# Attention denominators inverted by token, as 128x16 values, in place of reciprocals of whole rows

## The chip, the cores and the metric

One Trainium2 chip, all 8 cores. Each core computes one of 8 sequences of 512 tokens and 128 features; nothing passes between cores. The metric is the device time in microseconds of the slowest core.

## What is computed

A block in three steps, each with a residual: half of a feed-forward layer with 8 experts of which each token uses two (FFN1), an attention whose softmax is replaced by a second-order expansion, and half of the same feed-forward layer again (FFN2).

```
x = x + 0.5 * ffn(layernorm(x))
x = x + attn(layernorm(x))
x = x + 0.5 * ffn(layernorm(x))

# attn: 8 heads of 16
q, k = second_taylor_expansion(q), second_taylor_expansion(k)
kv_state = einsum('bhnd,bhne->bhde', k, v)
k_sum = sum(k, axis=2)
den = einsum('bhnd,bhd->bhn', q, k_sum)
out = einsum('bhnd,bhde->bhne', q, kv_state) / max(den, EPS)[..., None]
return out.reshape(b, n, h * dh) @ w_out
```

There is one denominator for each head and token, so 8 x 512 values in a core.

## The kernel before

It is written by hand for the five engines: each has a list of instructions in a fixed order, and semaphores tie them. Tokens lie in 4 chunks of 128 (TC), and attention works on two halves of 256 tokens (g = 0 and 1; HC = 2 chunks each, TH = 256). Features lie in the partitions, tokens in the columns, from the normalised rows (transposed by PE) up to the projection.

Both feed-forward layers are run in units (`ffn` on each engine): in unit u, PE multiplies by the first weights (`mm1`, L789 to L794, each as three products of rounded parts), ACT rounds (`round_h`, L594), DVE takes the rest (`split_h`, L1136), and three units later PE multiplies by the second weights (`mm2`, L768 to L770). `misc` puts other work of PE between the `mm1` and the `mm2` of a unit; `before_split` and `after_split` do the same on DVE.

Attention of a half: `query_forms(g, p)`, p from 0 to 4, makes the expanded queries two at a time into one of two PSUM banks (z), and ACT's `square` (L688) moves them to SBUF. A query form waits until the square of the one two before it is done. `heads_sums` (L1000, L1006) multiplies the expanded queries with the summed keys and values. Its product has the 8 heads of 16 in the 128 partitions. For the outputs (`heads_out`, bank N) that is the numerator; for the denominators (`heads_den`, banks DEN and Q, one chunk of 128 tokens each) every one of the 16 rows of a head holds the same value, so the same number is there 16 times. `invert_den` (DVE) floors them (L1307) and takes the reciprocal of all 128x128 (L1309), once for each chunk. `divide` (L1315) multiplies the numerator in PSUM by it; `project` (L1028) multiplies with the output weights, and `add_attention` (L1279) adds to x. Statistics, the power on POOL (L470), normalised rows (L1195) and their transposes (L850) follow, and FFN2 starts on that half.

Half 0 is done before FFN2. PE's order there is `heads_den(0)`, `heads_out(0)`, `query_forms(1, 1)`, `project(0)`, `query_forms(1, 2)` to `(1, 4)`, transposes. Half 1 is done inside FFN2: `heads_den(1)` in unit 1, `heads_out(1)` in unit 2, `project(1)` in unit 5, the transposes of its rows in unit 7; DVE does `invert_den` in units 1 and 2, `divide(1)` at the start of unit 4 and the addition in unit 5. In unit 3 PE transposes the experts' gates of half 0 (L882), and in unit 4 `gate_rows` spreads two of them over the bank Q (L924), which it may write once the denominators there are read.

Of the kernel before, what the change touches and what calls it, by code (L numbers as in the profile page):

```python
# [32 lines left out]
ALU = mybir.AluOpType  # L33
# [149 lines left out]
def macaron(nc, x_d, gamma_d, wq_d, wkv_d, wo_d, gw_d, gb_d, w1_d, b1_d, w2_d, b2_d, out_d):  # L183
    with ExitStack() as ctx:
# [6 lines left out]
        def sem(name):  # L191
            return ctx.enter_context(nc.semaphore(name))
# [57 lines left out]
        def place(where, *shape):  # L250
            size = 1
            for n in shape:
                size *= n
            used[where] += size
            return room[where][:, used[where] - size:used[where]]
# [9 lines left out]

        numA, denA = (place("stage", HEADS, NP, DH).rearrange("p (h a e) -> p h a e", h=HEADS, a=NP) for _ in range(2))
        numB, denB = (place("stage", HG, NQ, DH).rearrange("p (k j e) -> p k j e", k=HG, j=NQ) for _ in range(2))
        den, rden, onT = (place("stage", TH) for _ in range(3))


        z = pb("z", [P, 2, CU, TH])
# [14 lines left out]
        kvT = N[:, 0:HG * FF].rearrange("p (k f) -> p k f", k=HG)  # L286
        kvA_p = DEN[:, 0:HG * P].rearrange("p (h e) -> p h e", h=HEADS)
        kvB_p = Q[:, 0, 0:HG * QUAD].rearrange("p (k e) -> p k e", k=HG)
        den_c = [DEN[:, 0:P], Q[:, 0, 0:P]]
        M_tok = M[:, 0:TH].rearrange("p (c d) -> p c d", c=HC)  # L290
        Q_tok = Q[:, 0, :].rearrange("p (c d) -> p c d", c=HC)

# [36 lines left out]
        phk_step, phk_dve, phk_pool = sem("phk_step"), sem("phk_dve"), sem("phk_pool")  # L329
        kvT_full, kvs_ready, kvA_full, kvB_full, kvA_ready, kvB_ready = (  # L330
            sem(n) for n in ("kvT_full", "kvs_ready", "kvA_full", "kvB_full", "kvA_ready", "kvB_ready"))
        den_full, out_full, den_floored, den_ready, on_ready = (
            sem(n) for n in ("den_full", "out_full", "den_floored", "den_ready", "on_ready"))

        parts = [(w, e) for e in range(E) for w in (1, 2)]
        part_hi = [w1h[:, e, :] if w == 1 else w2h[:, e, :, :].rearrange("p k d -> p (k d)") for w, e in parts]
# [253 lines left out]
        def _(act):  # L590
# [17 lines left out]
            def round_xT(o):  # L608
# [2 lines left out]
                src = N if o == LN1 + 1 else M  # L611
                act.activation(hi[:, half(o % NH)], src[:, 0:TH], ACT.Copy).then_inc(xT_hi, 1)

            def exps(r):
                act.wait_ge(shifted, r + 1)
                act.activation(ex[:, route_chunks(r), :], lg[:, route_chunks(r), :], ACT.Exp).then_inc(exp_done, 1)
# [82 lines left out]
            def ffn(f):  # L699
                for u in range(UNITS + LAG + 1):  # L700
                    if f == FFN1:
                        for n in range(PARTS):
                            if HI_UNIT.get(n) == u:
                                round_part(n)
                    if u < UNITS:
                        round_h(f * UNITS + u)
                    for i, q in enumerate(PAIRS):
                        if ffn_of(q) == f and PAIR_UNITS[i] == u:
                            copy_rows(i)
                    if f == FFN1:  # L710
                        if u == 0:
                            round_xT(LN1 + 1)
                        if u == 3:
                            exps(0)
                        if u == 7:
                            copy_gT(0)
                        if u == 17:
                            act.wait_ge(bias_ready, 1)
                        if u in SCALE_UNITS:
                            scale_weights(SCALE_UNITS.index(u))  # L720
                        if u in ROUND_UNITS:
                            round_weights(ROUND_UNITS.index(u))
                        if u == 30:
                            round_xT(LN_ATTN)
                        if u in (32, 33):
                            copy_kv(0, u - 32)
                            place_kv(u - 32)
                    else:
                        if u == 0:
                            exps(1)  # L730
                        if u == 3:
                            copy_gT(1)
                        if u == 7:
                            round_xT(LN2 + 1)
                        if u == 9:
                            exps(2)
                        if u == 13:
                            copy_gT(2)
# [17 lines left out]
            round_xT(LN_ATTN + 1)  # L756
            place_kvA()
            square(0, 4)
            for p in range(QCH // 2 - 1):
                square(1, p)  # L760
            round_xT(LN2)
            square(1, QCH // 2 - 1)
# [3 lines left out]
        def _(pe):  # L766
# [143 lines left out]
            def gate_rows(i):  # L910

                q = PAIRS[i]
                pe.wait_ge(gT_ready, route_of(q) + 1)
                if i == 0:
                    pe.wait_ge(w_lo[6], 1)
                    pe.wait_ge(pick_ready, 1)
                    pe.matmul(Q_bank, pick[:, ORDER[q][1], :], gTs[:, :], start=True, stop=True).then_inc(row_full, 1)
                else:
                    if i == 1:
                        pe.wait_ge(den_floored, TC)  # L920
                    else:
                        pe.wait_ge(row_ready, i)
                    for n in range(2):
                        mm = pe.matmul(Q[:, n, :], pick[:, ORDER[q + n][1], :], gTs[:, tokens(q)], start=(n == 0), stop=(n == 1))  # L924
                    mm.then_inc(row_full, 1)
# [83 lines left out]

            def heads_den(g):  # L1010

                need(pe, den_floored, g * HC)
                for c in range(HC):
                    if c == 1:

                        pe.wait_ge(kvB_ready, 2)
                    tok = slice(g * TH + c * P, g * TH + (c + 1) * P)
                    heads_sums(g, den_c[c], denA, denB, tok).then_inc(den_full, 1)

            def heads_out(g):  # L1020
                pe.wait_ge(kvB_ready, 2)
                need(pe, on_ready, g)
                heads_sums(g, N[:, 0:TH], numA, numB, half(g)).then_inc(out_full, 1)

            def project(g):
# [16 lines left out]
            def misc(f, u):  # L1042
                if f == FFN1:
                    for e in range(1, E):
                        if PROJECT_UNIT[e] == u:
                            project_weights(e)
                for i, q in enumerate(PAIRS):
                    if ffn_of(q) == f and PAIR_UNITS[i] == u:
                        gate_rows(i)
                if f == FFN1:  # L1050
                    if u == 0:
                        transpose_xn(LN1 + 1)
                    if u == 2:
                        logits(0)
                    if u == 7:
                        transpose_gates(0)
                    if u == 18:
                        centre_weights()
                    if u == 28:
                        transpose_sum(0)  # L1060
                    if u == 30:
                        transpose_xn(LN_ATTN)
                    if u == 32:
                        keys_values(0)
                else:
                    if u == 0:
                        logits(1)
                    if u == 1:
                        heads_den(1)
                    if u == 2:  # L1070
                        heads_out(1)
                    if u == 3:
                        transpose_gates(1)
                    if u == 5:
                        pe.wait_ge(gT_plain, 2)
                        project(1)
                    if u == 7:
                        transpose_xn(LN2 + 1)
                    if u == 8:
                        logits(2)  # L1080
                    if u == 13:
                        transpose_gates(2)
# [29 lines left out]
            transpose_kv()  # L1112
            query_forms(1, 0)
            heads_den(0)
            heads_out(0)
            query_forms(1, 1)
            pe.wait_ge(wo_loaded, 16)
            project(0)
            for p in range(2, QCH // 2):
                query_forms(1, p)  # L1120
            transpose_xn(LN2)
            keep_busy(3)
# [7 lines left out]
        def _(dve):  # L1130
# [169 lines left out]
                    dve.tensor_tensor(t, src.unsqueeze(2).to_broadcast([P, HG, NQ, DH]), mask,  # L1300
                                      ALU.mult).then_inc(kvB_ready, 1)

            def invert_den(t):
                c = t % HC
                part = slice(c * P, (c + 1) * P)
                dve.wait_ge(den_full, t + 1)
                dve.tensor_scalar(den[:, part], den_c[c], 2 * DEN_EPS, None, ALU.max).then_inc(den_floored, 1)  # L1307
                dve.wait_ge(den_floored, t + 1)
                dve.reciprocal(rden[:, part], den[:, part]).then_inc(den_ready, 1)  # L1309

            def divide(g):
                dve.wait_ge(out_full, g + 1)
                dve.wait_ge(den_ready, (g + 1) * HC)
                need(dve, res_full, RES_ATTN + g)
                dve.tensor_tensor(onT, N[:, 0:TH], rden, ALU.mult).then_inc(on_ready, 1)  # L1315

            def ffn(f):
                for u in range(UNITS + LAG + 2):
# [22 lines left out]
            def before_split(f, u):  # L1341
# [11 lines left out]
                else:  # L1353
# [10 lines left out]
                        second_expert(2)  # L1364
                    if u == 11:
                        gate_values(2)
                    if u == 4:
                        divide(1)

            def after_split(f, u):  # L1370
                if f == FFN1:
# [24 lines left out]
                    if u == 34:  # L1396
                        key_features(0, 0)
                else:
                    if u in (1, 2):
                        invert_den(HC + u - 1)  # L1400
                    if u == 5:
                        add_attention(1)
                        statistics(LN2 + 1)
# [39 lines left out]
            split_xT(LN_ATTN + 1)  # L1443
            place_kvB()
            invert_den(0)
            invert_den(1)
            divide(0)
            add_attention(0)
            statistics(LN2)
# [37 lines left out]
```

## Time and profile before

| | us |
|---|---|
| median of 3 runs | 148.79 |
| profiled execution | 148.6 |
| its span, slowest core | 146.9 |
| spans of the 8 cores | 145.7 to 146.9 |

The profile is one execution on the slowest core. In it PE is busy for 95% of the span, DVE for 67%, ACT for 47% and POOL for 33%. The chain that ended last is 74% PE and 8% DVE. A busy share is an average over stages, so the two places that the change touches have to be read in the timeline: the time between 80 and 89 us, where half 0 of the attention ends and FFN2 opens, and 90 to 104 us, where half 1 is done between FFN2's units. PEld is PE's weight loads, which run ahead of and beside the matmuls; their starts give the order in which PE takes up its work.

### The profile page before, as it was taken

What the parts mean: (1) busy time and instruction counts of PE and PEld (TensorE: products, weight loads), DVE (VectorE), ACT (ScalarE), POOL (GpSimd) and SP (SyncE); (2) the same over time, 40 slices, a digit from 0 to 9 for tenths busy, and PEclk for the clock granted to TensorE, in tenths of its full rate; (3) what the DMA queues carried; (4) which work ended last, traced back from release to release, by engine and by line L of the source; (5) the groups of instructions that cost most, each with busy time, mean ns of one, the idle gap of its engine ahead of it and who ended that gap; (6) DMA issues with size and microseconds to landing.
All of it is one profiled execution on the core that took longest, in us unless ns stands there. A gap on an engine that the chain in (4) does not pass through costs nothing.

```text
span 146.9 us, 2886 instructions; the slowest of 8 cores (145.7 to 146.9 us)
## 1 busy us (share of the span) xinstructions
PE 138.9 (95%) x1052; PEld 119.3 (81%) x1052; DVE 98.5 (67%) x253; ACT 69.7 (47%) x140; POOL 47.9 (33%) x73
## 2 busy tenths in 40 slices
PE   6999999999999999699979989999799999999992
PEld 6787977777789999698847578689699998888992
DVE  2648896575876766944594754997689747566562
ACT  3037658776754753344755044363343544344410
POOL 7406223346296393316750010000322024032030
PEclk9999999999999999999999999999999999999999
DMA  3669995184012442110000000001100037400602
GB/s 115 56 201 211 252 289 185 36 180 34 4 40 11 36 63 51 25 36 0 0 4 0 4 0 0 7 2 26 46 4 0 2 72 129 91 15 21 36 0 71
DMA packets 10119, 8.65 MB, mean 59 GB/s; under 512 B 1458, under 2 KB 8306, under 8 KB 10106
## 3 DMA queue, kind: packets, MB, share of 16 engines
q1 hardware_dynamic: 9962, 8.22, 27.3%
q10 hardware_dynamic: 144, 0.26, 0.6%
q8 instruction: 8, 0.13, 0.4%
q14 instruction: 5, 0.04, 0.1%
HBM read 8.16 MB, written 0.29 MB: 58 GB/s over the span
## 4 chain that ended last, share of the span: by engine, by line
PE 74%; issue 12%; DVE 8%; POOL 2%; ACT 2%; DVEq 0%; POOLq 0%; ACTq 0%
PE z L789 6%; PE z L794 6%; PE z L790 6%; PE y L770 6%; PE y L769 6%; PE y L768 6%; PE N L768 3%; PE y L1087 3%; PE N L770 3%; PE N L769 3%; PE DEN L794 3%; PE DEN L789 3%; PE DEN L790 3%; PE Q L900 3%; POOL rstd L470 2%
## 5 line engine op out<-in xcount | busy, mean ns | idle before, releaser
L594 ACT ACTIVATE hh<-z 128x512 fp32r<-128x512 f32 x46 | 27.5, 598 | 34.7 <-PE z L794 34.4
L1136 DVE SCALAR_TENSOR_TENSOR hl<-z,hh 128x512 fp32r<-128x512 f32 x46 | 31.6, 688 | 18.0 <-ACT hh L594 17.5
L524 POOL TENSOR_TENSOR acc<-acc,gy 128x256 f32<-128x256 f32 (+1 forms) x18 | 16.7, 930 | 42.7 <-DVE gy L1160 42.7
L768 PE MATMUL y<-hh,w2h 128*128 128x256 f32 (+1 forms) x72 | 24.3, 337 | 0.0
L789 PE MATMUL z<-xTh,w1h 128*128 128x256 f32 (+1 forms) x76 | 22.4, 313 | 0.3 <-DVE w1l L1267 0.3
L769 PE MATMUL y<-hl,w2h 128*128 128x256 f32 (+1 forms) x72 | 21.9, 304 | 0.0
L770 PE MATMUL y<-hh,w2l 128*128 128x256 f32 (+1 forms) x72 | 21.9, 304 | 0.0
L790 PE MATMUL z<-xTh,w1l 128*128 128x256 f32 (+1 forms) x76 | 21.6, 303 | 0.0
L794 PE MATMUL z<-xTl,w1h 128*128 128x256 f32 (+1 forms) x76 | 18.1, 303 | 0.0
L1136 DVE SCALAR_TENSOR_TENSOR hl<-DEN,hh 128x512 fp32r<-128x512 f32 x18 | 12.4, 690 | 7.8 <-ACT hh L594 7.6
L594 ACT ACTIVATE hh<-DEN 128x512 fp32r<-128x512 f32 x18 | 10.8, 598 | 11.5 <-PE DEN L794 11.3
L789 PEld LDWEIGHTS z<-xTh,w1h 128*128 128x128 f32 x76 | 14.3, 188 | 1.9 <-issue 0.6
L516 POOL TENSOR_TENSOR w2l<-stage,w2h 128x512 fp32r<-128x512 f32 x8 | 10.3, 1293 | 16.4 <-ACT w2h L640 16.4
L470 POOL TENSOR_TENSOR rstd<-var,mhalf 128x2 f32<-128x2 f32 x6 | 4.4, 726 | 32.7 <-DVE var L1186 28.3
L768 PEld LDWEIGHTS y<-hh,w2h 128*128 128x128 f32 x72 | 13.5, 188 | 1.8 <-issue 0.7
L769 PEld LDWEIGHTS y<-hl,w2h 128*128 128x128 f32 x72 | 13.6, 189 | 1.7 <-issue 1.2
L790 PEld LDWEIGHTS z<-xTh,w1l 128*128 128x128 f32 x76 | 14.3, 189 | 0.7
L770 PEld LDWEIGHTS y<-hh,w2l 128*128 128x128 f32 x72 | 13.5, 188 | 0.7
L794 PEld LDWEIGHTS z<-xTl,w1h 128*128 128x128 f32 x76 | 12.1, 189 | 0.7
L768 PE MATMUL N<-hh,w2h 128*128 128x256 f32 (+1 forms) x32 | 10.8, 336 | 0.0
L769 PE MATMUL N<-hl,w2h 128*128 128x256 f32 (+1 forms) x32 | 9.8, 307 | 0.0
L770 PE MATMUL N<-hh,w2l 128*128 128x256 f32 (+1 forms) x32 | 9.8, 307 | 0.0
(226 smaller groups left out, 283.9 us busy)
## 6 DMA issues: line engine op xcount, KB each, us to landing
stage<-in_w SPq DMA_DIRECT2D x15, 256.0 KB, 6.2
gate<-gates_dr SPq DMA_DIRECT2D x14, 128.0 KB, 4.6
gate<-gates_dr SPq DMA_DIRECT2D x6, 256.0 KB, 5.6
stage<-in_w ACTq DMA_DIRECT2D x1, 256.0 KB, 3.5
x<-in_x SPq DMA_DIRECT2D x2, 128.0 KB, 3.6
out<-x SPq DMA_DIRECT2D x2, 128.0 KB, 1.7
phq<-in_wkv SPq DMA_DIRECT2D x1, 128.0 KB, 6.2
phq<-in_wq SPq DMA_DIRECT2D x1, 64.0 KB, 6.6
```

What stands on the lines that cost most here:

```text
L470: pool.tensor_tensor(rstd[:, chunks(o % NH)], var[:, chunks(o % NH)], mhalf[:, :], ALU.pow).then_inc(rstd_ready, 1)
L516: pool.tensor_tensor(part_lo[n][rows], stage[rows, n, :], part_hi[n][rows].bitcast(F32), ALU.subtract).then_inc(w_lo[n], 1)
L524: pool.tensor_tensor(acc[:, tokens(q)], acc[:, tokens(q)], gy[:, q % 2, 0:width(q)], ALU.add).then_inc(acc_done, 1)
L594: act.activation(hh[:, v % RING, :], z_of(v), ACT.Relu).then_inc(h_hi, 1)
L768: pe.matmul(out, a_hi, b_hi, start=start, stop=False)
L769: pe.matmul(out, a_hi, b_lo, start=False, stop=False)
L770: return pe.matmul(out, a_lo, b_hi, start=False, stop=stop)
L789: pe.matmul(out[:, cc * w:(cc + 1) * w], w1h[:, e, col], x_hi, start=(cc == 0), stop=False)
L790: pe.matmul(out[:, cc * w:(cc + 1) * w], w1l[:, e, col], x_hi, start=False, stop=False)
L794: mm = pe.matmul(out[:, cc * w:(cc + 1) * w], w1h[:, e, col], x_lo, start=False, stop=(cc == len(cols) - 1))
L900: mm = pe.matmul(projected(e), less_last[:, :], stage[:, 2 * e, :], start=True, stop=(e >= COLUMN_EXPERTS))
L1136: dve.scalar_tensor_tensor(hl[:, v % RING, :], z_of(v), 0.0, hh[:, v % RING, :].bitcast(F32), ALU.max, ALU.subtract).then_inc(h_lo, 1)
```

## The change

The denominators of a half are now one group of 256 columns in the bank DEN. ACT copies them to SBUF (`copy_den`), PE transposes the two chunks into the bank Q (`transpose_den`), so that tokens lie in the partitions. There DVE reads one of every 16 equal columns, floors 128x16 values and takes their reciprocal, and a copy repeats each 16 times again (`invert_den`). PE multiplies these with the identity, which transposes them back, into the other half of the bank Q (`spread_rden`). ACT copies the numerators to SBUF (`copy_out`), as the division now has its other operand in PSUM. Every wide floor and reciprocal is gone. In half 0 `query_forms(1, 1)` stands between the denominators and their transposes, and `query_forms(1, 2)` between the spread and the projection; in FFN2 the transposes are in unit 2 ahead of `heads_out(1)`, the spread in unit 3 ahead of the gates' transposes, DVE's inversion in unit 2 and its division in unit 3, each behind the split of its unit. `gate_rows` in unit 4 waits for the division.

```diff
@@ -265,7 +265,8 @@
 
         numA, denA = (place("stage", HEADS, NP, DH).rearrange("p (h a e) -> p h a e", h=HEADS, a=NP) for _ in range(2))
         numB, denB = (place("stage", HG, NQ, DH).rearrange("p (k j e) -> p k j e", k=HG, j=NQ) for _ in range(2))
-        den, rden, onT = (place("stage", TH) for _ in range(3))
+        den, rden, onT, out_s = (place("stage", TH) for _ in range(4))
+        den_t, rden_t = (place("stage", HC, HEADS).rearrange("p (c h) -> p c h", c=HC) for _ in range(2))
 
 
         z = pb("z", [P, 2, CU, TH])
@@ -286,7 +287,8 @@
         kvT = N[:, 0:HG * FF].rearrange("p (k f) -> p k f", k=HG)
         kvA_p = DEN[:, 0:HG * P].rearrange("p (h e) -> p h e", h=HEADS)
         kvB_p = Q[:, 0, 0:HG * QUAD].rearrange("p (k e) -> p k e", k=HG)
-        den_c = [DEN[:, 0:P], Q[:, 0, 0:P]]
+        den_p = DEN[:, 0:TH]
+        denT_p = Q[:, 0, :].rearrange("p (c h e) -> p c h e", c=HC, h=HEADS)
         M_tok = M[:, 0:TH].rearrange("p (c d) -> p c d", c=HC)
         Q_tok = Q[:, 0, :].rearrange("p (c d) -> p c d", c=HC)
 
@@ -329,8 +331,8 @@
         phk_step, phk_dve, phk_pool = sem("phk_step"), sem("phk_dve"), sem("phk_pool")
         kvT_full, kvs_ready, kvA_full, kvB_full, kvA_ready, kvB_ready = (
             sem(n) for n in ("kvT_full", "kvs_ready", "kvA_full", "kvB_full", "kvA_ready", "kvB_ready"))
-        den_full, out_full, den_floored, den_ready, on_ready = (
-            sem(n) for n in ("den_full", "out_full", "den_floored", "den_ready", "on_ready"))
+        den_full, den_copied, denT_full, out_full, den_floored, den_inverted, den_ready, rden_spread, out_copied, on_ready = (
+            sem(n) for n in ("den_full", "den_copied", "denT_full", "out_full", "den_floored", "den_inverted", "den_ready", "rden_spread", "out_copied", "on_ready"))
 
         parts = [(w, e) for e in range(E) for w in (1, 2)]
         part_hi = [w1h[:, e, :] if w == 1 else w2h[:, e, :, :].rearrange("p k d -> p (k d)") for w, e in parts]
@@ -610,6 +612,15 @@
                 hi = nTh if LN_ATTN <= o < LN2 else xTh
                 src = N if o == LN1 + 1 else M
                 act.activation(hi[:, half(o % NH)], src[:, 0:TH], ACT.Copy).then_inc(xT_hi, 1)
+
+            def copy_den(g):
+                act.wait_ge(den_full, g + 1)
+                act.activation(den, den_p, ACT.Copy).then_inc(den_copied, 1)
+
+            def copy_out(g):
+                act.wait_ge(out_full, g + 1)
+                need(act, on_ready, g)
+                act.activation(out_s, N[:, 0:TH], ACT.Copy).then_inc(out_copied, 1)
 
             def exps(r):
                 act.wait_ge(shifted, r + 1)
@@ -726,6 +737,10 @@
                             copy_kv(0, u - 32)
                             place_kv(u - 32)
                     else:
+                        if u == 1:
+                            copy_den(1)
+                        if u == 2:
+                            copy_out(1)
                         if u == 0:
                             exps(1)
                         if u == 3:
@@ -756,7 +771,10 @@
             round_xT(LN_ATTN + 1)
             place_kvA()
             square(0, 4)
-            for p in range(QCH // 2 - 1):
+            copy_den(0)
+            square(1, 0)
+            copy_out(0)
+            for p in range(1, QCH // 2 - 1):
                 square(1, p)
             round_xT(LN2)
             square(1, QCH // 2 - 1)
@@ -917,7 +935,7 @@
                     pe.matmul(Q_bank, pick[:, ORDER[q][1], :], gTs[:, :], start=True, stop=True).then_inc(row_full, 1)
                 else:
                     if i == 1:
-                        pe.wait_ge(den_floored, TC)
+                        pe.wait_ge(on_ready, NH)
                     else:
                         pe.wait_ge(row_ready, i)
                     for n in range(2):
@@ -1009,17 +1027,27 @@
 
             def heads_den(g):
 
-                need(pe, den_floored, g * HC)
+                need(pe, den_copied, g)
+                heads_sums(g, den_p, denA, denB, half(g)).then_inc(den_full, 1)
+
+            def transpose_den(g):
+
+                pe.wait_ge(den_copied, g + 1)
+                pe.wait_ge(kvB_ready, 2)
                 for c in range(HC):
-                    if c == 1:
-
-                        pe.wait_ge(kvB_ready, 2)
-                    tok = slice(g * TH + c * P, g * TH + (c + 1) * P)
-                    heads_sums(g, den_c[c], denA, denB, tok).then_inc(den_full, 1)
+                    mm = pe.transpose(Q[:, 0, c * P:(c + 1) * P], den[:, c * P:(c + 1) * P], ident[:, :])
+                mm.then_inc(denT_full, 1)
+
+            def spread_rden(g):
+
+                pe.wait_ge(den_ready, g + 1)
+                for c in range(HC):
+                    mm = pe.matmul(Q[:, 1, c * P:(c + 1) * P], rden[:, c * P:(c + 1) * P], ident[:, :], start=(c == 0), stop=(c == HC - 1))
+                mm.then_inc(rden_spread, 1)
 
             def heads_out(g):
                 pe.wait_ge(kvB_ready, 2)
-                need(pe, on_ready, g)
+                need(pe, out_copied, g)
                 heads_sums(g, N[:, 0:TH], numA, numB, half(g)).then_inc(out_full, 1)
 
             def project(g):
@@ -1068,8 +1096,10 @@
                     if u == 1:
                         heads_den(1)
                     if u == 2:
+                        transpose_den(1)
                         heads_out(1)
                     if u == 3:
+                        spread_rden(1)
                         transpose_gates(1)
                     if u == 5:
                         pe.wait_ge(gT_plain, 2)
@@ -1112,11 +1142,14 @@
             transpose_kv()
             query_forms(1, 0)
             heads_den(0)
+            query_forms(1, 1)
+            transpose_den(0)
             heads_out(0)
-            query_forms(1, 1)
+            spread_rden(0)
+            query_forms(1, 2)
             pe.wait_ge(wo_loaded, 16)
             project(0)
-            for p in range(2, QCH // 2):
+            for p in range(3, QCH // 2):
                 query_forms(1, p)
             transpose_xn(LN2)
             keep_busy(3)
@@ -1300,19 +1333,20 @@
                     dve.tensor_tensor(t, src.unsqueeze(2).to_broadcast([P, HG, NQ, DH]), mask,
                                       ALU.mult).then_inc(kvB_ready, 1)
 
-            def invert_den(t):
-                c = t % HC
-                part = slice(c * P, (c + 1) * P)
-                dve.wait_ge(den_full, t + 1)
-                dve.tensor_scalar(den[:, part], den_c[c], 2 * DEN_EPS, None, ALU.max).then_inc(den_floored, 1)
-                dve.wait_ge(den_floored, t + 1)
-                dve.reciprocal(rden[:, part], den[:, part]).then_inc(den_ready, 1)
+            def invert_den(g):
+                dve.wait_ge(denT_full, g + 1)
+                dve.tensor_scalar(den_t, denT_p[:, :, :, 0], 2 * DEN_EPS, None, ALU.max).then_inc(den_floored, 1)
+                dve.wait_ge(den_floored, g + 1)
+                dve.reciprocal(rden_t, den_t).then_inc(den_inverted, 1)
+                dve.wait_ge(den_inverted, g + 1)
+                dve.tensor_copy(rden.rearrange("p (c h e) -> p c h e", c=HC, h=HEADS),
+                                rden_t.unsqueeze(3).to_broadcast([P, HC, HEADS, DH])).then_inc(den_ready, 1)
 
             def divide(g):
-                dve.wait_ge(out_full, g + 1)
-                dve.wait_ge(den_ready, (g + 1) * HC)
+                dve.wait_ge(out_copied, g + 1)
+                dve.wait_ge(rden_spread, g + 1)
                 need(dve, res_full, RES_ATTN + g)
-                dve.tensor_tensor(onT, N[:, 0:TH], rden, ALU.mult).then_inc(on_ready, 1)
+                dve.tensor_tensor(onT, out_s, Q[:, 1, :], ALU.mult).then_inc(on_ready, 1)
 
             def ffn(f):
                 for u in range(UNITS + LAG + 2):
@@ -1364,8 +1398,6 @@
                         second_expert(2)
                     if u == 11:
                         gate_values(2)
-                    if u == 4:
-                        divide(1)
 
             def after_split(f, u):
                 if f == FFN1:
@@ -1396,8 +1428,10 @@
                     if u == 34:
                         key_features(0, 0)
                 else:
-                    if u in (1, 2):
-                        invert_den(HC + u - 1)
+                    if u == 2:
+                        invert_den(1)
+                    if u == 3:
+                        divide(1)
                     if u == 5:
                         add_attention(1)
                         statistics(LN2 + 1)
@@ -1443,7 +1477,6 @@
             split_xT(LN_ATTN + 1)
             place_kvB()
             invert_den(0)
-            invert_den(1)
             divide(0)
             add_attention(0)
             statistics(LN2)
```

## Rows read from the trace of the kernel before

**Rows 1.** The page, part 1: busy time and share of PE and the others.

```profile
PE 138.9 (95%) x1052; PEld 119.3 (81%) x1052; DVE 98.5 (67%) x253; ACT 69.7 (47%) x140; POOL 47.9 (33%) x73
```

**Rows 2.** Waits of PE: us in total, times, longest.

```profile
PE M L850 <- DVE xn L1195: 1.5, 2, 0.9
```

**Rows 3.** The chain of waits, end of half 0's attention: start, us, what.

```profile
...
84.45 0.46 PE M L1028 x4
84.93 0.43 DVE x L1279
...
```

**Rows 4.** Timeline 80 to 89: start, us, what, count [idle before].

```profile
80.00 0.38 PEld L1000 LDWEIGHTS DEN<-phq,stage 128*32 128x32 f32 x16
...
81.89 0.59 PEld L1000 LDWEIGHTS N<-phq,stage 128*32 128x32 f32 x16 [0.17 <-issue]
...
82.89 0.65 PE L1006 MATMUL N<-phq,stage 128*64 128x256 f32 x4
83.47 0.19 PEld L768 LDWEIGHTS z<-nTh,wu_h 128*128 128x128 f32 x1 [0.39 <-issue]
...
83.59 0.42 DVE L1315 TENSOR_TENSOR stage<-N,stage 128x256 f32<-128x256 f32 x1
...
84.17 0.53 PEld L1028 LDWEIGHTS M<-wo,stage 128*128 128x128 f32 x4
...
84.62 0.19 PEld L768 LDWEIGHTS z<-nTh,wu_h 128*128 128x128 f32 x1
...
87.82 0.20 PEld L850 LDWEIGHTS M<-ident,xn 128*128 128x128 f32 x2 [0.77 <-DVE xn L1195]
...
88.30 0.38 ACT L612 ACTIVATE xTh<-M 128x256 fp32r<-128x256 f32 x1 [1.36 <-PE M L850]
```

**Rows 5.** The same view, 90.8 to 100.7: half 1, inside FFN2.

```profile
90.86 0.38 PEld L1000 LDWEIGHTS DEN<-phq,stage 128*32 128x32 f32 x16
...
92.74 0.19 PEld L789 LDWEIGHTS z<-xTh,w1h 128*128 128x128 f32 x1 [0.17 <-issue]
...
93.64 0.59 PEld L1000 LDWEIGHTS N<-phq,stage 128*32 128x32 f32 x16
...
93.94 0.28 DVE L1307 TENSOR_SCALAR stage<-DEN 128x128 f32<-128x128 f32 x1
...
95.12 0.11 DVE L1250 TENSOR_TENSOR second<-rank,red 128x16 f32<-128x16 f32 x1
...
95.22 0.19 PEld L789 LDWEIGHTS z<-xTh,w1h 128*128 128x128 f32 x1 [0.39 <-issue]
...
95.99 0.68 DVE L1136 SCALAR_TENSOR_TENSOR hl<-z,hh 128x512 fp32r<-128x512 f32 x1
...
96.13 0.40 PE L882 MATMUL M<-ident,gates_hl 128*40 128x128 f32 x2
...
96.59 0.28 DVE L1307 TENSOR_SCALAR stage<-Q 128x128 f32<-128x128 f32 x1
...
100.61 0.69 DVE L1136 SCALAR_TENSOR_TENSOR hl<-z,hh 128x512 fp32r<-128x512 f32 x1 [0.82 <-ACT hh L594]
```

**Rows 6.** Groups of DVE by form: count, busy us, mean ns, idle before.

```profile
L1309 DVE RECIPROCAL stage<-stage 128x128 f32<-128x128 f32 x4 | 3.8, 953 | 0.1
...
L1442 DVE COPY stage<-N 128x320 f32<-128x320 f32 x1 | 0.5, 491 | 0.4 <-PE N L977 0.4
...
L1213 DVE TENSOR_REDUCE lg<-M 128x16 f32<-128x32 f32 x2 | 0.4, 181 | 0.0
...
L1243 DVE RECIPROCAL rcp<-total 128x2 f32<-128x2 f32 x2 | 0.3, 158 | 0.0
...
L1381 DVE TENSOR_SCALAR centre<-ident 128x128 f32<-128x128 f32 x1 | 0.2, 218 | 0.0
```

**Rows 7.** Granted clock in tenths (page, part 2), and PE's longest idle.

```profile
PEclk9999999999999999999999999999999999999999
...
62.20 0.44 PE L850 MATMUL M<-ident,xa 128*128 128x128 f32 x2 [1.15 <-DVE xa L1195]
```

## The prediction

> **What bounds the kernel now.** The page's first part comes first: the matrix engine (PE) is busy for nearly the whole span [rows 1], so anything that adds to its order of work, or makes it wait, is a candidate to show in the end. The list of PE's waits comes second: the largest entry is for the normalised rows of the feed-forward layer behind the attention, once for each half of the tokens, 0.9 us at the most [rows 2]. The chain of waits comes third. Around the end of the first half's attention it runs through the projection on PE and then VectorE's (DVE's) addition to x [rows 3]: the reader is to see that the chain stands on PE up to the projection, not on the reciprocals, and that after it everything hangs on how early the projection is done. Last, the timelines of the two places where the change acts: half 0, before the second feed-forward layer (FFN2) opens [rows 4], and half 1, inside units 1 to 4 of FFN2 [rows 5]. In the second PE's rows follow each other without a gap: there PE alone sets the pace. The groups of DVE give prices [rows 6].
>
> **Half 0, step by step.** I follow PE by the starts of its weight loads. Today: denominators in two halves of 128 tokens from 80.00 to 81.89, sums of the outputs 81.89 to 83.47 (1.58), one query form 83.47 to 84.17 (0.70), and at 84.17 the projection, which found its input ready: the division ran from 83.59 for 0.42 [rows 4]. The four reciprocals of 0.95 [rows 6] (two per half) lay behind these matmuls and cost the path nothing, so making them small gains nothing there.
>
> In the new order the denominators of 256 tokens are one group of the same form as the outputs', 1.58: 80.00 to 81.58. The query form (1,1) stands next and ends at 82.28. Meanwhile ScalarE (ACT) copies the sums: the last matmul ends 0.07 after the next load starts (82.89 + 0.65 against 83.47), 0.05 of handoff as in 83.54 to 83.59, 0.38 for a 128x256 copy [rows 4], so 82.08. The wait that is added to the transposes is therefore met in time. Behind the copy on ACT stands the square (1,0), which nothing needs before the query form (1,2). Two transposes of 128x128 take 0.20 of PE, and their result can be read 0.48 after their start (87.82 to 88.30) [rows 4]: PE goes on at 82.48, DVE starts at 82.76.
>
> DVE's three new operations: the floor is a short read from PSUM, 0.18, with its handoff 0.21. A reciprocal is 0.16 for 2 elements and 0.95 for 128, so by a straight line about 0.25 for 16, with handoff 0.28 (bounds 0.16 and 0.95). The spread copy of 256 elements from SBUF has no row of its own: 0.22 for 128 elements out of SBUF and 0.49 for 320 out of PSUM are the bounds; I take 0.32, nearer to the one with the same memory, with handoff 0.35 [rows 6]. Together 0.84, done at 83.60. PE's sums of the outputs cover this: 82.48 to 84.06. Were they shorter, the cover would be gone at 0.46 less.
>
> Then the spread through the identity: four instructions of a full 128x128 fp32 product, as the projection has; 0.45 of PE (84.17 to 84.62), and DVE could go on 0.76 after their start (84.17 to 84.93) [rows 3, 4]. So 84.06 to 84.51 on PE, DVE at 84.82. ACT's copy of the outputs is done at 84.56 (84.06 + 0.07 + 0.05 + 0.38) and not the last to come; square (1,1) waits behind it, and query form (1,3) waits for that square, with time to spare. The division, 0.42, ends at 85.24 and PE sees it at 85.29. Query form (1,2), moved ahead of the projection, ends at 85.21, so it is hidden under the division. The projection starts at 85.29 in place of 84.17: **+1.12**. All behind it (addition, statistics, rows, transposes, opening of FFN2) keeps its length, as it hangs on the projection [rows 3], and the two query forms that remain fit before the transposes at 87.82 [rows 4].
>
> **Half 1.** PE's pieces today: denominators 90.86 to 92.74 (1.88), unit 2's products 0.90, outputs 93.64 to 95.22 (1.58), unit 3's products 0.91 [rows 5]. New: denominators 1.58 (-0.30), transposes +0.20, spread +0.45. On DVE the first reciprocal goes: gate values start at 93.94, where the floor stands today, take 0.87 (95.12 to 95.99), the split of unit 2 takes 0.60 more (95.99 to 96.59) [rows 5]; the new inversion is queued behind these and starts at 95.41, ends at 96.25, and is seen by PE at 96.30. PE comes to the spread at 90.86 + 1.58 + 0.90 + 0.20 + 1.58 + 0.91 = 96.03 and waits **0.27**. Queued behind it on PE are the gates' transposes, the second product of unit 0 and unit 4's, so all of FFN2 pays. Half 1: -0.30 + 0.20 + 0.45 + 0.27 = **+0.62**. ACT's copies stand behind the roundings of units 1 and 2 and before that of the next unit, whose product PE issues later anyway. The gates' rows now wait for the division instead of the floor: it stands behind the split of unit 3, which DVE ends about 1.4 after unit 3's products, so near 97.5, and ends near 98.0, while PE comes there after the spread, the transposes and a second and a first product, near 98.4. That wait costs nothing, but 0.4 more would show. No DMA is issued or removed; the gates' store and loads on SP only follow ACT's copy of the gates, in the same place.
>
> **Sum.** 1.12 + 0.62 = 1.74. The profiled execution took 148.6 us (its span is 146.9, with 1.7 around it), so 150.3; the median of the runs shown, 148.79, lies 0.2 above it: 150.5. Bounds: with a spread that costs PE as little as the transposes (0.20, ready after 0.48) and the cheap ends on DVE (0.65 for three), half 0 is +0.84 and half 1 +0.18, together 1.0; with the dear ends (1.71 for three), half 0 is +1.58 and half 1 +1.49, together 3.1. So 149.8 to 151.9.
>
> **The rivals.**
> (a) The dear end: the small reciprocal, or the copy that reads one value 16 times, costs as the wide rows do. Then DVE's chain, not PE, sets both halves: 151.9. For it: no row shows either shape. Against: every 16-element row of DVE is short.
> (b) The relief counts. DVE gives up 2.5 us in units 1 to 3 of FFN2 (two floors and two reciprocals of half 1), and if it is late there, the addition for half 1 comes sooner and PE's last wait for rows, 0.9 [rows 2], goes; with no wait at the spread either, 150.5 - 0.27 - 0.89 = 149.3. Against: at 100.61, just before that addition, DVE had itself waited 0.82 for ACT [rows 5], so it isn't late there.
> (c) The other side, clearly slower: PE's clock. After its last query form PE would be idle until the transposes: the form ends near 87.1 and the rows come at 88.9, about 1.6 us. The longest idle of PE in the trace before is 1.15, and the granted clock stays at the top in all slices [rows 7]. If it fell from 2.4 to 1.2 GHz there, the opening of FFN2 would take twice: the matmuls from 88.68 (88.30 + 0.38) to 90.86 are 2.2 us, to 92.74 4.1 us [rows 4, 5], so 152.7 to 154.6. It decides only if the granted clock falls in that idle, and no row shows an idle of PE as long.
>
> The Trainium skill, "TensorE: Matmul & The Clock Gate", Part 1, says that the clock gate follows how busy PE has been, so that idle stretches bring the lower level back; and Part 4 says that transposes do not count as work for it. By that rule the sum could be (c)'s; by the rows, which show the top level after an idle of 1.15, it is 150.5.
>
> That the new order is not carried out as written is no case of its own: each wait is in the program.
>
> **How the numbers follow.** The likeliest case, the sum, gets 0.70, with 149.8 to 151.2 as its own range (the cheap bound, and half of the way to the dear one); (a) 0.13; (b) 0.09; (c) 0.08. The range leaves out (c) and a little beyond (a) and (b): 149.2 to 152.0. Two per cent, about what a measurement of this kernel can tell from no change, is 3.0 us: slower by more starts at 151.8. That takes (c) and half of (a), 0.14; faster by over 2% would need a (b) of four times its size, 0.02; within 2% the rest, 0.84.
>
> **What would show it.** In the profile after: the projection of half 0 about 5.3 us after the start of the denominators, not 4.2; PE's weight loads in the order denominators, query form, transposes, outputs, spread, query form, projection; reciprocals of some 0.25; a wait of PE for DVE's spread copy in unit 3, about 0.3; the wait for rows in unit 7 unchanged at about 0.9; the granted clock at the top behind the longer idle before FFN2. The prediction is wrong if the copy or the reciprocal lies far from its price, if PE waits for ACT's copies, if the gates' rows wait for the division, or if the second half of FFN2 takes up the delay.

## The result, and the profile after

| | before, us | after, us |
|---|---|---|
| median | 148.77 | 150.93 (150.81 to 150.99) |
| ratio, 95% interval | | 1.0148 [1.0133, 1.0163] |
| span of the profiled execution | 146.9 | 149.3 |

The kernel is slower by 1.5%: +2.16 us, where +1.74 was forecast; 150.93 lies in the range 149.2 to 152.0. Medians here and below take in every run; ratios are of the runs in the fast state alone, since a few runs show a lower granted clock and take some 10% longer.

The waits of PE after (us in total, times, longest), which answer to [rows 2]:

```profile
PE M L868 <- DVE xn L1228: 2.5, 2, 1.6
...
PE Q L1045 <- DVE stage L1342: 0.2, 1, 0.2
```

The wait for the normalised rows is longer by 1.0 in all, and there is a new entry, for the spread of half 1. The timeline of half 0 (start, us, what, count, idle before), which answers to [rows 4]:

```profile
80.22 0.59 PEld L1018 LDWEIGHTS DEN<-phq,stage 128*32 128x32 f32 x16
...
81.81 0.19 PEld L786 LDWEIGHTS z<-nTh,wu_h 128*128 128x128 f32 x1 [0.39 <-issue]
...
81.92 0.39 ACT L618 ACTIVATE stage<-DEN 128x256 f32<-128x256 f32 x1 [1.65 <-PE DEN L1024]
...
82.52 0.24 PEld L1038 LDWEIGHTS Q<-ident,stage 128*128 128x128 f32 x2
...
82.93 0.59 PEld L1018 LDWEIGHTS N<-phq,stage 128*32 128x32 f32 x16 [0.17 <-issue]
...
83.03 0.17 DVE L1338 TENSOR_SCALAR stage<-Q 128x16 f32<-128x16 f32 x1 [2.99 <-PE Q L1038]
83.24 0.25 DVE L1340 RECIPROCAL stage<-stage 128x16 f32<-128x16 f32 x1
83.53 0.29 DVE L1342 COPY stage<-stage 128x256 f32<-128x256 f32 x1
...
84.51 0.52 PEld L1045 LDWEIGHTS Q<-ident,stage 128*128 128x128 f32 x4 [0.39 <-issue]
...
84.63 0.39 ACT L623 ACTIVATE stage<-N 128x256 f32<-128x256 f32 x1 [1.83 <-PE N L1024]
...
85.32 0.42 DVE L1349 TENSOR_TENSOR stage<-stage,Q 128x256 f32<-128x256 f32 x1 [1.49 <-PE Q L1045]
...
85.85 0.52 PEld L1056 LDWEIGHTS M<-wo,stage 128*128 128x128 f32 x4
...
89.50 0.44 PE L868 MATMUL M<-ident,xn 128*128 128x128 f32 x2 [1.57 <-DVE xn L1228]
...
90.47 0.19 PEld L807 LDWEIGHTS z<-xTh,w1h 128*128 128x128 f32 x1
```

The three short operations of DVE (0.17, 0.25, 0.29) lie wholly behind PE's sums of the outputs. The projection stands 85.85 - 80.22 = 5.63 after the start of the denominators, against 84.17 - 80.00 = 4.17 before [rows 4]: 1.46 later. The same view for half 1, which answers to [rows 5]:

```profile
92.52 0.59 PEld L1018 LDWEIGHTS DEN<-phq,stage 128*32 128x32 f32 x16
...
94.10 0.19 PEld L807 LDWEIGHTS z<-xTh,w1h 128*128 128x128 f32 x1 [0.39 <-issue]
...
94.81 0.23 PEld L1038 LDWEIGHTS Q<-ident,stage 128*128 128x128 f32 x2
...
95.22 0.59 PEld L1018 LDWEIGHTS N<-phq,stage 128*32 128x32 f32 x16 [0.17 <-issue]
...
96.80 0.19 PEld L807 LDWEIGHTS z<-xTh,w1h 128*128 128x128 f32 x1 [0.39 <-issue]
...
97.12 0.17 DVE L1338 TENSOR_SCALAR stage<-Q 128x16 f32<-128x16 f32 x1
...
97.61 0.29 DVE L1342 COPY stage<-stage 128x256 f32<-128x256 f32 x1
...
97.96 0.52 PEld L1045 LDWEIGHTS Q<-ident,stage 128*128 128x128 f32 x4 [0.39 <-DVE stage L1342]
...
98.40 0.21 PEld L900 LDWEIGHTS M<-ident,gates_hl 128*40 128x40 f32 x2
...
102.03 0.53 PEld L1056 LDWEIGHTS M<-wo,stage 128*128 128x128 f32 x4
...
106.47 0.44 PE L868 MATMUL M<-ident,xn 128*128 128x128 f32 x2 [0.89 <-DVE xn L1228]
```

From the denominators to the projection it is 9.51 now. Before it was 8.80, by this row of the kernel before and the start at 90.86 [rows 5]:

```profile
99.66 0.53 PEld L1028 LDWEIGHTS M<-wo,stage 128*128 128x128 f32 x4
```

So half 1 costs 0.71, and 1.46 + 0.71 = 2.17 is the whole difference of the medians. (The two profiled spans differ by 2.4, as this execution came to the denominators 0.22 later, at 80.22 and not 80.00.) The wait for rows in unit 7 is 0.89, as in the kernel before, so nothing behind takes the delay up.

### The profile page after: what moved, and what is told of

It reads as the page before. It is cut to its first block, busy times and chain, and to the rows that moved or that the text cites. A ratio compares the mean times of both kernels' runs of the same rounds, so it can differ in the third digit from the quotient of the medians.

```text
span 149.3 us, 2831 instructions; the slowest of 8 cores (147.9 to 149.3 us)
## 1 busy us (share of the span) xinstructions
PE 140.1 (94%) x1024; PEld 119.6 (80%) x1024; DVE 95.5 (64%) x251; ACT 71.3 (48%) x144; POOL 47.9 (32%) x73
## 4 chain that ended last, share of the span: by engine, by line
PE 74%; issue 12%; DVE 8%; POOL 2%; ACT 2%; DVEq 0%; POOLq 0%; ACTq 0%
PE z L807 6%; PE z L812 6%; PE z L808 6%; PE y L788 6%; PE y L787 6%; PE y L786 6%; PE N L786 3%; PE y L1117 3%; PE N L788 3%; PE N L787 3%; PE Q L918 3%; PE DEN L812 3%; PE DEN L807 3%; PE DEN L808 3%; POOL rstd L472 1%
```

## Experiments

All times are medians; "before" ran beside them each time, at 148.71 to 148.79.

| run | us | ratio to before [95%] |
|---|---|---|
| half 0 alone | 150.24 | 1.0102 [1.0074, 1.0129] |
| half 1 alone | 149.41 | 1.0051 [1.0037, 1.0066] |
| query form behind the projection | 150.66 | 1.0135 [1.0108, 1.0163] |
| before, short reciprocals | 148.63 | 0.9989 [0.9975, 1.0003] |
| no spread | 149.83 | 1.0076 [1.0061, 1.0091] |
| transposes twice | 151.12 | 1.0164 [1.0143, 1.0184] |
| inversion early in half 1 | 150.33 | 1.0110 [1.0094, 1.0126] |
| before, denominators early | 148.17 | 0.9961 [0.9948, 0.9974] |
| half 1 alone, inversion early | 149.00 | 1.0031 [1.0015, 1.0047] |
| denominators early, short inversion | 149.06 | 1.0034 [1.0018, 1.0050] |

My theory (A) was that PE's order of work sets both places, with the division that half 0's projection waits for, so that what the change adds there is the price. Against it stood that each handoff between engines costs the same (B), that the query form (1,2), which was moved ahead of the projection, does it (C), and that the wide reciprocals were on the path after all (D).

**Which half.** The change in half 0 alone, then in half 1 alone:

```diff
+NEW = (1, 0)
...
             def transpose_den(g):
...
+                if not NEW[g]:
+                    return
...
+            def invert_old(t):
...
+                dve.reciprocal(rden[:, part], den[:, part]).then_inc(den_ready, 1)
...
-                    if u == 2:
-                        invert_den(1)
-                    if u == 3:
-                        divide(1)
+                    if u in (1, 2):
+                        invert_old(HC + u - 1)
```

The second kernel has `NEW = (0, 1)` and the old order of PE and DVE in half 0.

> Only half 0 gets the new inversion; half 1 keeps the wide reciprocals and its old places. Theory A (PE's order is longer: transposes, spread, a second change between full and narrow weight tiles, and the projection that comes after them): the projection stands 5.6 us after the start of the denominators in place of 4.2, and 1.4 to 1.5 us of the 2.2 are lost here: 150.2. Theory B (the price is that of the handoffs between engines, of which each half got the same number): half of the loss, 149.9 or less.

> Only half 1 gets the new inversion. Theory A: denominators -0.3, transposes +0.2 (0.4 with the change of tile, which the products of unit 2 no longer pay), spread +0.45, a wait of 0.2 to 0.3 for DVE's copy: +0.6, so 149.4. Theory B: +1.1, so 149.9.

Measured 150.24 (+1.52) and 149.41 (+0.69 over the 148.72 beside them). The sum of 2.21 is the whole change, and the two are unequal although each half got the same handoffs. (B) had 149.9 for half 1 and falls there; half 0's interval alone (149.8 to 150.6) would not exclude it. The rows agree with (A): from the denominators to the projection it is 5.63 in the first kernel's half 0 (80.17 to 85.80) and 9.48 in the second's half 1 (90.89 to 100.37). In half 0 not all of the price is PE's own products. From the outputs' sums to the projection it was 0.70 before, the query form, and is 0.81 + 0.42 + 0.11 = 1.34 now, over the spread and DVE's division; that is 0.64 of the 1.46.

**The wide reciprocals.** In the kernel before, only 16 of each 128 columns (HEADS * HC) are inverted; the others are left out, so the output is another:

```diff
-                dve.reciprocal(rden[:, part], den[:, part]).then_inc(den_ready, 1)
+                dve.reciprocal(rden[:, c * P:c * P + HEADS * HC], den[:, c * P:c * P + HEADS * HC]).then_inc(den_ready, 1)
```

> The kernel before, but each reciprocal takes only the first 16 of its 128 columns (the other columns keep what lies there), so DVE is relieved of about 0.7 us four times and nothing else changes. Theory A: the wide reciprocals lay behind PE in both halves, so nothing: 148.6 to 148.8. Rival D (they held the division of half 0, or DVE was late in FFN2): 147.5 to 148.2.

The reciprocals' group fell from 953 ns each [rows 6] to 253, and the time is the same, 148.63 with an interval that takes in 1:

```profile
L1309 DVE RECIPROCAL stage<-stage 128x16 f32<-128x16 f32 x4 | 1.0, 253 | 0.1
```

(D), which had 147.5 to 148.2, falls. The rows show one small thing that the reciprocals did hold. In unit 3 of the kernel before, PE went on to the gates' transposes 0.05 after DVE had the gate values (95.90 + 0.17 = 96.07), which stood behind half 1's first reciprocal:

```profile
95.90 0.17 DVE L1261 TENSOR_TENSOR gates_hl<-gates_hl 128x16 fp32r<-128x16 f32 x1
...
96.12 0.12 PEld L882 LDWEIGHTS M<-ident,gates_hl 128*40 128x40 f32 x2
...
96.25 0.19 PEld L768 LDWEIGHTS y<-hh,w2h 128*128 128x128 f32 x1
```

With short reciprocals the gate values are done in time:

```profile
95.36 0.17 DVE L1261 TENSOR_TENSOR gates_hl<-gates_hl 128x16 fp32r<-128x16 f32 x1
95.38 0.19 PEld L789 LDWEIGHTS z<-xTh,w1h 128*128 128x128 f32 x1 [0.38 <-issue]
...
96.10 0.20 PEld L882 LDWEIGHTS M<-ident,gates_hl 128*40 128x40 f32 x2
...
96.31 0.19 PEld L768 LDWEIGHTS y<-hh,w2h 128*128 128x128 f32 x1
```

From unit 3's first product to the work behind the gates' transposes it is 0.93 (95.38 to 96.31) against 1.03 before (95.22 [rows 5] to 96.25). So by these rows shorter reciprocals where they stood were worth 0.1, which the time can't tell from nothing.

**The moved query form.**

```diff
             spread_rden(0)
-            query_forms(1, 2)
             pe.wait_ge(wo_loaded, 16)
             project(0)
-            for p in range(3, QCH // 2):
+            for p in range(2, QCH // 2):
```

> The changed kernel with query form (1,2) behind the projection again, both halves new. Theory A: the division, not the query form, releases the projection; PE idles where the form stood, the projection comes 0.1 sooner at most and the form still fits behind it: 150.8 to 150.9. Rival C (the moved query form, 0.7 us of PE, is what delays the projection): 150.2.

150.66, a little under what (A) had, with an interval that takes in the changed kernel's 1.0148. The rows settle it:

```profile
79.98 0.59 PEld L1018 LDWEIGHTS DEN<-phq,stage 128*32 128x32 f32 x16
...
85.61 0.52 PEld L1056 LDWEIGHTS M<-wo,stage 128*128 128x128 f32 x4 [0.82 <-issue]
...
90.23 0.19 PEld L807 LDWEIGHTS z<-xTh,w1h 128*128 128x128 f32 x1
```

The projection again comes 5.63 after the denominators, and FFN2 opens 10.25 after them, as in the changed kernel (90.47 - 80.22). PE idles where the form stood. The form (1,2) was hidden under the division, as the prediction had it; (C) falls. The other moved form, (1,1), stands on half 0's path ahead of the transposes, and no run moved it. It covers ACT's copy of the denominators, which ended at 82.31 (81.92 + 0.39); with the 0.05 of handoff the transposes could have begun at 82.36 without it, so by these rows I estimate that it costs 0.16 (82.52 - 82.36).

**The spread.**

```diff
-                        spread_rden(1)
...
-            spread_rden(0)
...
-                dve.wait_ge(rden_spread, g + 1)
+                dve.wait_ge(den_ready, g + 1)
...
-                dve.tensor_tensor(onT, out_s, Q[:, 1, :], ALU.mult).then_inc(on_ready, 1)
+                dve.tensor_tensor(onT, out_s, rden, ALU.mult).then_inc(on_ready, 1)
```

> The changed kernel without the two products that transpose the inverses back: the division multiplies by the spread values as they lie, by token, so the output is another, and the rest stands. It shows what this step holds. Theory A: half 0's division then waits for ACT's copy of the outputs only (0.3 sooner) and the projection, behind a query form, comes 0.4 to 0.5 sooner; half 1 loses 0.44 of products and the wait of 0.25: 149.7 to 149.9. Theory B (the number of handoffs): two of twelve gone, 150.5.

149.83, 1.1 under the changed kernel, as (A) had it. Half 0 without the spread:

```profile
80.09 0.59 PEld L1018 LDWEIGHTS DEN<-phq,stage 128*32 128x32 f32 x16
...
84.38 0.19 PEld L786 LDWEIGHTS z<-nTh,wu_h 128*128 128x128 f32 x1 [0.39 <-issue]
...
85.46 0.52 PEld L1056 LDWEIGHTS M<-wo,stage 128*128 128x128 f32 x4 [0.31 <-issue]
```

The projection is at 5.37, only 0.26 sooner, where 0.4 to 0.5 was expected: most of half 0's loss is not the spread but that a query form and the transposes now stand ahead of the outputs' sums, and that the division waits for a copy of them. In half 1 it is 8.87 from the denominators to the projection (92.13 to 101.00) in place of 9.51, so 0.64 of the gain. The two make 0.90; the 0.2 that is left lies within the two intervals.

**The transposes.**

```diff
-                for c in range(HC):
+                for c in (0, 1, 0, 1):
                     mm = pe.transpose(Q[:, 0, c * P:(c + 1) * P], den[:, c * P:(c + 1) * P], ident[:, :])
```

> The changed kernel with each pair of transposes issued twice into the same place. The pair took 0.41 of PE's order in the trace, twice the 0.2 of the prediction. Theory A: 0.2 of these are the transposes, the rest is the step from full to narrow weight tiles, paid once: +0.2 per half, 151.2 to 151.4. Rival (a transpose that reads ACT's copy is itself dear): +0.4 per half, 151.7 or more.

```profile
82.30 0.46 PEld L1038 LDWEIGHTS Q<-ident,stage 128*128 128x128 f32 x4
...
82.93 0.59 PEld L1018 LDWEIGHTS N<-phq,stage 128*32 128x32 f32 x16 [0.17 <-issue]
...
97.98 0.52 PEld L1045 LDWEIGHTS Q<-ident,stage 128*128 128x128 f32 x4 [0.17 <-DVE stage L1342]
```

Four transposes hold PE for 82.93 - 82.30 = 0.63, two for 0.41: a pair is 0.22, and 0.19 is paid once at the step to the narrow tiles. The rival, 0.4 for a pair, falls. The time, 151.12, lies under the expected 151.2, and its interval overlaps the changed kernel's; the rows say why the rise is so small. Half 0 is longer by 0.22 (80.01 to 85.86, so 5.85), but half 1 by nothing (92.55 to 102.06, so 9.51): there the extra time came out of the wait at the spread (0.39 to 0.17 in the weight loads' rows), which I had overlooked.

**The wait at half 1's spread.**

```diff
                     if u == 2:
                         gate_values(1)
+                        invert_den(1)
...
-                    if u == 2:
-                        invert_den(1)
```

> The changed kernel with half 1's inversion on DVE ahead of the split of unit 2 instead of behind it. Theory A: PE's wait of 0.2 to 0.4 at half 1's spread goes, and the split of unit 2, 0.8 later, is still in time for unit 4's products: 150.6 to 150.7. Rival: the split comes too late and unit 4 waits: 150.9 or more.

```profile
96.29 0.19 PEld L807 LDWEIGHTS z<-xTh,w1h 128*128 128x128 f32 x1 [0.38 <-issue]
...
96.99 0.52 PEld L1045 LDWEIGHTS Q<-ident,stage 128*128 128x128 f32 x4
```

150.33, below the expected 150.6. Without the wait, unit 3's products hold PE for 0.70, against 1.16 in the changed kernel (96.80 to 97.96): the wait was 0.46 and not the 0.2 of PE's own column. By the rows half 1 gained 0.45 (92.01 to 101.07, so 9.06 in place of 9.51). The medians differ by 0.6; the part above 0.45 is not explained by rows, and lies within the two intervals. With the old half 0 the same edit gave

> Only half 1 has the new inversion, and it stands ahead of the split of unit 2, so PE's wait at the spread is gone. What is left of half 1 is then PE's own products: denominators -0.30, transposes with the change of tile +0.41 (-0.4 for the changes that the products of units 2 and 3 no longer pay), spread +0.44, +0.09 for the gates' transposes behind it. Theory A: +0.2 to +0.3 over the kernel before, 148.9 to 149.1. Theory B (handoffs): as half1_new, 149.4.

149.00 against 149.41, again 0.4. By the rows half 1 is then 9.06 (90.82 to 99.88), 0.26 above the 8.80 before, as the list of PE's pieces has it; the ratio says 0.46 (0.22 to 0.70).

**A faster version.** In the kernel before, with its wide reciprocals, half 1's denominators are begun in PE's idle time ahead of FFN2 (`den_pairs`, 8 instructions each with denA over 256 columns into the bank DEN; `den_rest` does those with denB):

```diff
+            den_pairs(0)
             transpose_xn(LN2)
-            keep_busy(3)
+            den_pairs(1)
+            keep_busy(1)
...
-                        heads_den(1)
+                        den_rest()
...
-                    if u in (1, 2):
+                    if u in (2, 3):
```

> The kernel before, with the wide reciprocals, and half 1's denominators as one group of 256 columns whose first sixteen products stand in the idle time of PE around the transposes that open FFN2, in place of filler products; only the last four stay in unit 1. The wide reciprocals then lie in units 2 and 3 of DVE. Theory A (PE's order is the price): 1.28 of PE go from unit 1; DVE's splits, now later than PE, give some of it back: 147.7 to 148.2. If DVE's wide reciprocals bind as soon as PE is relieved: 148.6 or more.

```profile
87.24 0.16 PEld L1025 LDWEIGHTS DEN<-phq,stage 128*32 128x32 f32 x8
...
91.09 0.20 PEld L1032 LDWEIGHTS DEN<-phq,stage 128*64 128x64 f32 x4
...
91.68 0.19 PEld L789 LDWEIGHTS z<-xTh,w1h 128*128 128x128 f32 x1 [0.39 <-DVE hl L1154]
...
94.32 0.19 PEld L789 LDWEIGHTS z<-xTh,w1h 128*128 128x128 f32 x1 [0.55 <-DVE hl L1154]
...
99.36 0.68 PE L1044 MATMUL M<-wo,stage 128*128 128x128 f32 x4 [0.31 <-DVE stage L1333]
```

148.17: faster than both kernels, by 0.4% over before. Of the 1.28 taken out of unit 1, less than half came through (0.54 by the medians). FFN2 opens 0.18 later (1.15 from the transposes to its first product, 87.88 to 89.03, against 0.97 before, 87.82 to 88.79). PE waits for DVE's split ahead of unit 3's products, 0.16 of the 0.55; the other 0.39, and all of it ahead of unit 2's products, stands behind such narrow sums without any wait too [rows 4, at 83.47]. And the projection waits 0.56 for the division, by the starts of the weight loads (0.78 from unit 5's last ones at 98.55, against 0.22 before, 99.44 to 99.66). With the short inversion of half 1 in the same place:

> The version with half 1's denominators begun in PE's idle time ahead of FFN2, and in it half 1's new inversion in place of the wide reciprocals (half 0 keeps the wide ones). There DVE is late after PE was relieved, so this asks what the short inversion is worth where DVE binds. If it pays once DVE binds: 148.0 or less, below the version with wide reciprocals (148.17). Theory A (its products stand in PE's order and its spread waits for DVE's routing all the same): 148.2 to 148.6.

149.06, above both expectations. PE's rows say why:

```profile
93.03 0.20 PEld L1080 LDWEIGHTS Q<-ident,stage 128*128 128x128 f32 x2 [0.49 <-ACT stage L632]
...
96.02 0.52 PEld L1089 LDWEIGHTS Q<-ident,stage 128*128 128x128 f32 x4 [0.27 <-DVE stage L1395]
```

The transposes wait for ACT's copy (0.49 in the weight loads), the spread for DVE, and both stand in PE's order. So even where DVE is late, the short inversion in this place loses 0.9 against the wide one; there I had not foreseen the wait for ACT.

## Why the prediction came out as it did

The direction and the main mechanism were as forecast: the wide reciprocals were worth next to nothing (short_recip), PE's order and half 0's division are the price, the query form (1,2) is hidden, and the two halves lose unequally. One reading was wrong: in half 1 of the kernel before PE did not set the pace alone, as it waited for DVE's gate values in unit 3. Otherwise sizes were off, 0.43 in all: +2.17 by the two profiles against +1.74.

**Half 0, +1.46 against +1.12.** The mis-sized term is "two transposes ... take 0.20 of PE": they took 0.41 (82.52 to 82.93), as the step from full to narrow weight tiles is paid behind them. The full tiles put between the denominators and the outputs' sums (query form and transposes) bring that step in; before, one narrow group followed the other. The rest is small: DVE went on 0.81 after the spread's start and not 0.76, and the projection 0.11 after the division and not 0.05. The denominators (1.59 against 1.58), the form (0.71 against 0.70), the outputs' sums (1.58), the spread (0.44 against 0.45) and the division (0.42) came as priced: 1.59 + 0.71 + 0.41 + 1.58 + 0.81 + 0.42 + 0.11 = 5.63.

**Half 1, +0.71 against +0.62.** Near as a sum, but by luck, as misses cancel. The transposes were 0.41 again, but unit 2's products, which I left at 0.90, fell to 0.71, as the step to the narrow tiles no longer stands behind them but behind the transposes. Unit 3's products are 0.70 and not 0.91, for another reason: the 0.91 held PE's wait for DVE's gate values (96.07, against the gates' transposes at 96.12). With that wait gone they take 0.72 ahead of the same transposes in short_recip (95.38 to 96.10). The wait at the spread is 0.46 and not 0.27; products and wait together are 1.16, where the prediction had 1.18. The gates' transposes and what follows took 0.09 more (3.63 from 98.40 to 102.03, against 3.54), which the prediction did not have: the transposes alone went from 0.13, behind the wait, to 0.22. In all -0.30 - 0.19 + 0.41 + 0.26 + 0.44 + 0.09 = 0.71, where 0.26 is 1.16 less the 0.90 before (95.22 to 96.12).

**DVE's three operations** were priced at 0.21, 0.28 and 0.35 with their handoffs. By the starts of the rows they are 0.21 and 0.29, and the copy itself is 0.29 (0.32 was taken), so the dear end (a) did not come.

**The relief (b)** did not come either: the wait for rows in unit 7 is 0.89 as before. What DVE's relief did give is the wait in unit 3 of the kernel before. Two further signs of being wrong did not show: ACT's copy of the denominators ended at 82.31, ahead of the transposes at 82.52, and the gates' rows, at 100.23, came after the end of the division at 99.46.

**The clock (c)** did not fall. PE idled 1.57 ahead of the transposes that open FFN2 (1.6 was forecast), and the granted clock is at the upper of its two levels, 2.4 GHz, in every slice (its mean is 1.000 on all 8 cores):

```profile
PEclk9999999999999999999999999999999999999999
```

The Trainium skill, "TensorE: Matmul & The Clock Gate", Part 1, says that idle brings the lower level back; after this idle of 1.57 the trace shows no fall.

## What to carry to other kernels

A cheaper operation on an engine that hides behind another was worth next to nothing here (0.1 by the rows), and the matrix products that made it cheaper cost 2.2 where the matrix engine sets the pace: first ask what released the next matmul. Rows without a marked gap can still hold a short wait: compare the start with the end of what the work reads. When matmuls of another tile shape are put between two groups of one shape, count the step between shapes as a cost of its own, and look which neighbour no longer pays it. Idle time of the matrix engine ahead of a wait is the place for work that stands on its path later.

## What the runs showed of the hardware

The step from full 128x128 weights to 128x32 ones held PE for about 0.19 beyond the products themselves: a pair of transposes was 0.41 ahead of the narrow tiles and 0.22 for two more, and unit 2's products were 0.90 ahead of narrow tiles and 0.71 ahead of full ones. Ahead of the 128x40 weights of the gates no such step shows: unit 3's products took 0.72 there in short_recip, and the spread 0.44 there (97.96 to 98.40) as it did ahead of full ones (84.51 to 84.95). A reciprocal of 16 columns took 253 ns against 953 for 128, as a straight line through the rows before would have it (0.25). Copying 256 values in SBUF from 16 that are each read 16 times took 294 ns, well under the 491 of the copy of 320 out of PSUM [rows 6].
